# Decoder layer on one core: another order of the steps on all four engines

## The diff under test

The steps and their count are the same; their order in the body differs on TensorE, ScalarE, VectorE and GpSimd, and the waits and bank numbers follow it. VectorE's body, cut to what moved:

```diff
                 step.restart()
                 if ahead:
                     if where != "fill":
+                        query_sums(i + 1, 0)
+                if here:
+                    choose_sides(i, 1)
+                    turn_to_guess(i, 1, 0)
+                    keep_top(i, 0)
+                if ahead:
+                    if where != "fill":
                         key_sums(i + 1, 0)
-                    if where != "fill":
-                        query_sums(i + 1, 0)
+                if here:
+                    search(i, 1, 0)
                 if ahead:
                     if where != "fill":
                         temperature(i + 1)
+                if behind:
+                    cross_max(i - 1)
+                if here:
+                    turn_to_guess(i, 1, 1)
                 if behind:
                     cross_scale(i - 1)
...
                     search(i, 2, 0)
+                    keep_top(i, 1)
                 if behind:
                     cross_statistics(i - 1, 1 - p)
                 if here:
-                    keep_top(i, 1)
                     turn_to_guess(i, 2, 1)
+                    search(i, 2, 1)
                 if ahead:
                     if where != "fill":
                         key_sums(i + 1, 1)
                 if here:
-                    search(i, 2, 1)
                     set_threshold(i, 2)
                     choose_sides(i, 3)
                     turn_to_guess(i, 3, 0)
                     turn_to_guess(i, 3, 1)
-                if behind:
-                    ffn_statistics(i - 1, 1 - p)
...
                     set_threshold(i, 3)
                     keep_top(i, 3)
+                if behind:
+                    ffn_statistics(i - 1, 1 - p)
...
                     search(i + 1, 0, 1)
+                    set_threshold(i + 1, 0)
                 if here:
                     mixing(i, p)
-                if ahead:
-                    choose_sides(i + 1, 1)
-                    set_threshold(i + 1, 0)
-                    turn_to_guess(i + 1, 1, 0)
-                    turn_to_guess(i + 1, 1, 1)
-                    keep_top(i + 1, 0)
-                    search(i + 1, 1, 0)
-                if here:
-                    cross_max(i)
```

GpSimd's body: `norm1` goes from the head of the next body to the end of this one, `normalise` stands right behind each `norms`, and the adapter map's residual additions go behind unit 2's first scaling:

```diff
                 if ahead:
                     if where != "fill":
                         norms(i + 1, 1)
-                if behind:
-                    add_x2(i - 1, 0, 1 - p)
-                if ahead:
                     if where != "fill":
                         normalise(i + 1, 1)
-                if behind:
-                    add_x2(i - 1, 1, 1 - p)
                 if here:
                     scale_probs(i, 1, 1)
                     scale_probs(i, 2, 0)
+                if behind:
+                    add_x2(i - 1, 0, 1 - p)
+                if here:
                     scale_probs(i, 2, 1)
+                if behind:
+                    add_x2(i - 1, 1, 1 - p)
```

On ScalarE the copies of a unit's scores and their sign sums stand ahead of the unit's exponentials (for unit 0 and unit 1), where they stood behind them:

```diff
+                    copy_scores(i, 0, 0) ... signs(i, 0, 1)
                 if behind:
+                    take_probs(i - 1, 2, 1, 1)
                 if here:
                     take_value(i, 1, p)
+                        exps(i, 0, 0)
```

More of the change, by code:

```diff
@@ L331, in decoder_layer @@
         LAST_BELOW = float(2 * (KEEP - WINDOW) - S)
-        FILL_BANK = (None, 0, 3, 1, 2, 0, 3, 1, 0, 1, 3, 0, 3, 2, 3, 1, 0)
+        FILL_BANK = (None, 2, 3, 0, 1, 2, 3, 0, 2, 3, 2, 0, 3, 1, 0, 3, 2)
         TURNED, BIASED, FILLED = 6, 10, 16
[L335 to L352, removed]
-        BANK_CT = 2
[L354 to L359, removed]
+        BANK_XT = (3, 3)
+        BANK_Q = (0, 0)
+        BANK_K = (2, 1)
+        BANK_G = (3, 2)
+        BANK_V = (2, 0)
+        BANK_QT = (1, 1)
+        BANK_KT = (3, 0)
+        BANK_U = (3, 1)
+        BANK_O = (1, 2)
+        BANK_X1T = (1, 0)
+        BANK_XV = (3, 0)
+        BANK_X2T = (3, 1)
+        BANK_F = (3, 0)
+        BANK_TMP = 3
+        BANK_KM = 0
+        BANK_KF = 3
+        BANK_RM = 2
+        BANK_CA = 3
+        BANK_CT = 2
+        BANK_CS = 3
+        BANK_P2 = 3
+        BANK_PC = 3
+        BANK_CN = (2, 1, 3, 1)
+        BANK_AT = (0, 3, 3, 2)
+        BANK_TP = ((2, 0, 2, 1), (0, 3, 3, 0), (0, 3, 2, 2), (2, 0, 3, 2))
         x_v = x.rearrange("b (t p) d -> b p t d", p=P)
@@ L920, in body @@
                     if where != "first":
+                        queries_to_16(i, 1)
+                    if where != "first":
                         take_key_sums(i)
                 if behind:
+                    take_probs(i - 1, 1, 1, 1)
                     exps(i - 1, 3, 0)
                 if here:
-                    if where != "first":
-                        take_key_moments(i)
+                    take_value(i, 0, p)
+                if behind:
+                    exps(i - 1, 3, 1)
+                if here:
                     if where != "first":
                         take_row_means(i)
-                    take_value(i, 0, p)
                     if where != "first":
@@ L957, in body @@
                         signs(i, 0, 1)
+                if behind:
+                    take_probs(i - 1, 2, 1, 1)
+                if here:
                     take_value(i, 1, p)
+                    if where != "first":
+                        exps(i, 0, 0)
                 if behind:
+                    take_attended(i - 1, 2)
                     take_probs(i - 1, 3, 0, 0)
@@ L963, in body @@
                     take_probs(i - 1, 3, 1, 1)
+                if here:
+                    if where != "first":
+                        exps(i, 0, 1)
+                if behind:
                     take_out(i - 1, 0, 1 - p)
+                    take_attended(i - 1, 3)
                 if here:
-                    exps(i, 1, 0)
-                if behind:
-                    take_attended(i - 1, 3)
+                    copy_scores(i, 1, 0)
                 if ahead:
@@ L972, in body @@
                 if here:
-                    copy_scores(i, 1, 0)
-                    exps(i, 1, 1)
+                    signs(i, 1, 0)
+                if behind:
+                    take_out(i - 1, 1, 1 - p)
+                if here:
+                    copy_scores(i, 1, 1)
                 if ahead:
@@ L977, in body @@
                         take_x(i + 1, 1)
-                if behind:
-                    take_out(i - 1, 1, 1 - p)
                 if here:
-                    signs(i, 1, 0)
-                    copy_scores(i, 1, 1)
+                    take_unsure(i, 0)
+                if ahead:
+                    if where != "fill":
+                        take_query(i + 1, 0)
+                if here:
                     signs(i, 1, 1)
@@ L996, in body @@
                     take_ctx(i - 1)
+                if here:
+                    exps(i, 1, 0)
+                    exps(i, 1, 1)
+                if behind:
                     take_a(i - 1)
@@ L1012, in body @@
                         take_query(i + 1, 1)
+                if behind:
+                    take_cross_probs(i - 1)
                 if here:
                     take_probs(i, 0, 0, 0)
+                    copy_scores(i, 2, 1)
                 if behind:
@@ L1022, in body @@
                 if here:
-                    take_probs(i, 0, 1, 0)
-                    exps(i, 2, 0)
+                    take_probs(i, 0, 1, 1)
                 if behind:
                     take_cross_value(i - 1, 1, 1 - p)
+                if ahead:
+                    if where != "fill":
+                        take_keys(i + 1, 0, 1 - p)
                 if here:
                     take_unsure(i, 1)
+                    copy_scores(i, 3, 0)
+                    signs(i, 3, 0)
                 if ahead:
@@ L1032, in body @@
                 if here:
-                    exps(i, 2, 1)
+                    copy_scores(i, 3, 1)
+                if ahead:
+                    if where != "fill":
+                        take_gate(i + 1, 0, 1 - p)
                 if behind:
@@ L1036, in body @@
                 if here:
-                    copy_scores(i, 3, 0)
+                    signs(i, 3, 1)
+                if ahead:
+                    if where != "fill":
+                        keys_to_16(i + 1, 0)
+                if here:
+                    take_attended(i, 0)
                 if behind:
                     take_x2(i - 1, 1)
[L1040 to L1043, removed]
+                if ahead:
+                    if where != "fill":
+                        take_gate(i + 1, 1, 1 - p)
                 if behind:
@@ L1048, in body @@
                     if where != "fill":
-                        take_gate(i + 1, 0, 1 - p)
+                        take_queries(i + 1, 0)
                 if here:
[L1051 to L1054, removed]
+                    take_unsure(i, 2)
             setup()
@@ L1093, in _ @@
             signs(0, 0, 1)
+            exps(0, 0, 0)
+            exps(0, 0, 1)
             take_gate(0, 0, 0)
```

(109 more changed lines are left out.)

391 lines of the change are left out of this document (135 added, 256 removed).

## The program it belongs to

```python
def heads(y):
    return y.reshape(B, S, H, dh).transpose(0, 2, 1, 3)
q = heads(x @ Wq + bq); k = heads(x @ Wk + bk); v = heads(x @ Wv + bv)
qn = q / jnp.maximum(jnp.linalg.norm(q, axis=-1, keepdims=True), 1e-12)   # kn likewise
scores = jnp.einsum('bhqd,bhkd->bhqk', qn, kn) / temp[:, None, None, :]
vals, idx = jax.lax.top_k(scores, max(1, S // 4))
w = jax.nn.softmax(vals, axis=-1)          # put back at idx, zeros elsewhere: attn
out = (attn @ v) @ Wo + bo
x = _layernorm(x + gate * out + (1.0 - gate) * x)      # gate = sigmoid(x @ Wg + bg)
x = _layernorm(x + softmax((x @ xWq + xbq) @ (ctx @ xWk + xbk).T) @ (ctx @ xWv + xbv))
x = _layernorm(x + einsum('k,kod,bsd->bso', weights, W[ids], x) + einsum('k,ko->o', weights, b[ids]))
```

## The kernel as it stood

| | before |
|---|---|
| median of 3 runs | 3402.09 us (3393.69 to 3403.3) |
| the profiled execution | 3392.61 us, span 3390.8 us |
| TensorE busy | 2904.1 us (86%) |
| VectorE busy | 2867.4 us (85%) |
| ScalarE busy | 2130.9 us (63%) |
| GpSimd busy | 1656.8 us (49%) |
| mean granted TensorE clock | 0.943 |
| first and last `cross_max` start (one a batch, 32) | 193.9 and 3347.5 us |

### Profiler output for the unedited kernel

One profiled execution on the slowest core, in us unless ns is written; L12 is line 12 of the kernel. 1 busy time (PEld: TensorE's weight loads), 2 busy tenths in 40 slices (PEclk: granted clock), 3 DMA queues, 4 the chain that ended last, 5 costly groups with the idle time before them and its releaser, 6 DMA issues. The chain is left out here.

```text
span 3390.8 us, 60163 instructions
## 1 busy us (share of the span) xinstructions
PE 2904.1 (86%) x16154; PEld 1599.2 (47%) x16154; DVE 2867.4 (85%) x10113; ACT 2130.9 (63%) x5970; POOL 1656.8 (49%) x2285
## 2 busy tenths in 40 slices
PE   7799989988998789988888899899988989889845
PEld 4445455544555344554444554445444445445423
DVE  5898889889898888988888888888888889889982
ACT  3666667655666556666666667666666766566641
POOL 3355545545554355544555455555544555445423
PEclk9899999999899899999998999999999999999977
DMA  6000000000000000000000000000000000000000
GB/s 214 8 17 23 23 24 23 21 5 23 23 23 21 4 23 23 23 21 5 24 23 23 24 20 11 17 23 23 23 24 20 5 23 24 23 20 17 4 17 13
DMA packets 43717, 80.57 MB, mean 24 GB/s; under 512 B 3914, under 2 KB 12106, under 8 KB 43186
## 3 DMA queue, kind: packets, MB, share of 16 engines
q1 hardware_dynamic: 41682, 69.18, 6.2%
q0 software_dynamic: 1504, 5.77, 0.5%
HBM read 58.16 MB, written 16.78 MB: 22 GB/s over the span
## 5 line engine op out<-in xcount | busy, mean ns | idle before, releaser
L523 POOL TENSOR_SCALAR probs<-probs,kept_inv 128x256 f32<-128x256 f32 x1024 | 484.6, 493 | 865.2 <-DVE kept_inv L1902 865.2
L1864 DVE SCALAR_TENSOR_TENSOR probs<-scores,threshold,probs 128x256 f32<-128x256 f32 x1011 | 441.9, 500 | 115.4 <-ACT probs L801 52.2
L826 ACT ACTIVATE probsT<-work_ps 128x512 f32<-128x512 f32 x512 | 291.2, 597 | 283.8 <-PE work_ps L1116 246.1
L1815 DVE TENSOR_SCALAR near<-scores,flip 128x256 int32<-128x256 int32 x1024 | 457.3, 515 | 3.4
L1116 PE MATMUL work_ps<-ident,probs 128*128 128x128 f32 x2072 | 327.7, 297 | 137.2 <-POOL probs L523 83.8
L791 ACT ACTIVATE scores<-score_ps,neg_guess 128x256 f32<-128x256 f32 x1024 | 396.4, 484 | 58.2 <-DVE kept_inv L1902 46.2
L811 ACT ACTIVATE near<-scores 128x256 f32<-128x256 f32 x1024 | 413.2, 424 | 12.3 <-DVE nearest L1831 10.4
L1827 DVE MATCH_REPLACE8 near<-nearest,near 128x256 f32<-128x256 f32 x1024 | 406.9, 407 | 0.0
L1823 DVE MAX8 nearest<-near 128x8 f32<-128x256 f32 x1024 | 358.3, 411 | 6.3 <-DVE near L1815 4.7
L1831 DVE MAX8 nearest<-near 128x8 f32<-128x256 f32 x1024 | 357.0, 410 | 0.0
L490 POOL TENSOR_TENSOR inv_norm<-sumsq,minus_half 128x32 f32<-128x32 f32 x64 | 350.6, 5478 | 5.3
(11 more groups left out here) (173 smaller groups left out, 5455.6 us busy)
## 6 DMA issues: line engine op xcount, KB each, us to landing
x_in<-in_x_dram SPq DMA_DIRECT2D x32, 512.0 KB, 4.0
x_res<-in_x_dram SPq DMA_DIRECT2D x32, 512.0 KB, 4.6
out_dram<-rows SPq DMA_DIRECT2D x32, 512.0 KB, 3.1
c_sb<-in_ctx_dram SPq DMA_DIRECT2D x32, 256.0 KB, 2.7
rows<-in_L_ffn_W_dram SPq DMA_DIRECT2D x8, 512.0 KB, 4.8
gate_t<-in_L_ffn_W_dram SPq DMA_DIRECT2D x3, 512.0 KB, 3.3
v_sb<-in_L_ffn_W_dram SPq DMA_DIRECT2D x3, 512.0 KB, 5.8
w_q<-in_L_attn_Wq_dram POOLq DMA_DIRECT2D x1, 1024.0 KB, 8.6
```

Of the source, the lines that this page charges most:

```text
L523: pool.tensor_scalar(probs[:, s % 2, h, j], probs[:, s % 2, h, j], kept_inv[:, s % 2, n:n + 1], 1.0, ALU.mult, ALU.mult).then_inc(s_pr, 1)
L826: act.activation(probsT[:, h, 2 * a:2 * a + 2], W[BANK_TP[s][2 * h + a]][:].rearrange("p (h k n) -> p h k n", h=2, k=NT), ACT.Copy).then_i ...
L1815: last = dve.tensor_scalar(near[:, h, j].bitcast(I32), scores[:, r, h, j].bitcast(I32), flip[:, r, n:n + 1].bitcast(I32), None, ALU.bitwis ...
L1864: step.mark(dve.scalar_tensor_tensor(out=probs[:, r, h, j], in0=scores[:, r, h, j], scalar=threshold[:, r, k:k + 1], in1=probs[:, r, h, j] ...
```

## Forecast, written ahead of the run

TensorE and VectorE were taken to share the limit, with only idle time and contention winnable. About 2 us a period over 31 periods gave 3402 - 62 = 3340 us, range 3255 to 3435 us.

## On the chip

Change in run time: -3.2%.

| | before | after |
|---|---|---|
| median | 3402.7 us (4 runs, 3393.69 to 3403.84) | 3289.67 us (4 runs, 3278.84 to 3296.75) |
| ratio after / before | | 0.9675, 95% interval 0.9657 to 0.9694 |
| span of the profiled execution | 3390.8 us | 3287.7 us |
| TensorE busy / idle | 2904.1 / 486.7 us | 2865.3 / 422.4 us |
| VectorE busy / idle | 2867.4 / 523.4 us | 2715.1 / 572.6 us |

A forecast was written before the change was run, and what follows sets the result against it.

The forecast's parts named there:

- Each of two engines is idle for about 12 us a period: TensorE and VectorE, busy 86% and 85%, each idle about 12 us of a 101.7 us period; only idle time and contention winnable.
- VectorE's 3.55 us ahead of the key sums: VectorE's wait for the next batch's key squares, 3.55 us a period, addressed by putting other steps ahead of the key sums.
- TensorE's 3.15 us ahead of turning the queries: TensorE's 3.15 us wait before turning the next batch's queries, addressed by turning them earlier.
- VectorE's 3.15 us for the sign sums: VectorE's 3.15 us wait for unit 0's sign sums, addressed by ScalarE summing the signs before the exponentials.
- TensorE's 3.21 us for the scaled cross-attention rows: TensorE's 3.21 us wait for those rows, addressed by placing a transpose of unit 0 before that step.
- The flips lose up to 4.4 us when the residual additions move: Unit 3's eight key flips, 6.57 us against 2.19 us elsewhere: up to 4.4 us freed if they no longer meet GpSimd.
- A third of TensorE's stalls, about 2 us a period: Credited share of TensorE's 3.21 + 3.15 = 6.4 us: about 2 us over 31 periods, 62 us.
- The strongest way to slower: Each batch waits 1.5 us more for GpSimd's scaled probabilities than it wins: 3449 us; chance of slower by over 0.3%: 0.25.

## Afterwards

### Why the prediction was right on the side and short on the size

The main cause of the measured 113 us (3402.7 to 3289.67 us) is contention between VectorE and GpSimd that the new order avoids. Unit 3's eight key flips took 6.57 us a batch beside GpSimd's normalisation and residual additions, and take 2.19 us now, beside GpSimd's power step (the inverse norms, one instruction of 5.46 us on 128 x 32), which does not slow them. All flips together went from 457.3 to 307.0 us, which is all of VectorE's saving but 2 us. Three runs show that this time is on the path. With the changed kernel's unit 3 flips made three times over and nothing else changed, VectorE was busy 215 us longer and the kernel 161 us slower, 0.75 us for each. With additions of GpSimd put back onto those flips the kernel took 3427.9 us, 135 us more than with the same additions beside them; this run also put the cross-attention statistics and a key sum of VectorE back to their old places, and that sum then waited 90 us for ScalarE. In the old order, moving the two residual additions off the flips, and the adapter map's statistics with them, took 62 us of flips and 43 us of time.

Contention is not the whole. In the old order, two moves of VectorE alone took unit 3's flips from 208.6 to 73.1 us in all and won nothing (3403.83 against 3397.4 us). And with unit 0's masking and what goes with it on VectorE put back in the changed kernel, it took 3359.87 us, only 38 us less than the kernel before, though its flips took 319 us. The periods tell the two apart. A plain period went from 94.0 to 90.6 us, and to 90.8 us with the masking put back: there the shorter flips and the new orders are enough. A period with a return to the loop's head went from 101.5 to 97.9 us, but to 103.2 us with the masking put back: there the gain hangs on the new place of the masking, without which TensorE stalls for 3.3 us and its granted clock is 0.50 for 13.7 us of such a period and not for 6.8.

At 0.75 us each the 150 us of flips are worth 113 us. That this is just the measured gain is luck in part: the price comes from adding time, and the added flips lengthened a plain period by 7.6 us and one with a restart by 2.6 us, where the change shortened both by about 3.5 us.

What the prediction said, point by point:

- *Each of two engines is idle for about 12 us a period, so only idle time and contention can be won.* Right in kind. The 12 us mix two kinds of period: a plain one had 7.3 us of idle time on TensorE and 8.7 on VectorE, one with a loop restart 11.3 and 15.3. The split was not foreseen: VectorE's idle time rose from 523 to 573 us, so the net gain on it is contention alone.
- *VectorE's 3.55 us ahead of the key sums and TensorE's 3.15 us ahead of turning the queries are addressed.* Wrong. Both bore the releaser "issue" and came 13 times in 32 batches: they are the restart of the loop, at the first step of each engine's body. The change put another step first and the waits went with it (43.7 to 41.8 us, and 39.4 to 46.7 us).
- *VectorE's 3.15 us for the sign sums goes.* The wait fell from 108.2 to 46.3 us in all, and VectorE's wait for the count of unsure rows rose from 11.2 to 105.2 us. It moved.
- *TensorE's 3.21 us for the scaled cross-attention rows goes.* Right: 46.6 to 12.2 us. With unit 0's masking and what goes with it put back on VectorE alone, this wait returned (55.7 us) and the changed kernel lost 70 us, nearly all in the periods with a loop restart. On the old order the same move took the wait to 17.4 us and cost 0.5%.
- *The flips lose up to 4.4 us when the residual additions move.* The size was right, (208.6 - 70.2) / 32 = 4.3 us for unit 3's flips and 4.7 us for all, the reason half right. With the additions (and the adapter map's statistics) moved away the flips kept 395 us, as the normalisation still met them. The rest came from the key sums placed behind the second search, which push the power step onto the flips: with them and the same statistics moved, and the additions left, unit 3's flips were down to 73.1 us.
- *A third of TensorE's stalls, about 2 us a period, is credited.* This is the term that was mis-sized: 113 / 31 = 3.65 us a period was won. The sum credited a third of TensorE's two listed stalls, one of them not removable, and left the 4.4 us of contention out of it, though that was the only listed item that removes work time and not a wait. Priced at even three quarters it would have given 3.3 us.
- *The strongest way to slower: unit 0's scaled probabilities reach TensorE late.* This did not happen in the full change (83.8 to 36.6 us of that wait). With VectorE's masking moved alone on the old order, the kernel was 0.5% slower, but that wait hardly grew (89.3 us); TensorE's wait for GpSimd's normalised rows did, from 20.0 to 62.6 us.

The parts do not add. Relative to the changed kernel, putting the contention back costs 135 us and putting the masking back 70 us, together more than the 113 us won. And the new orders of VectorE and GpSimd over the old ones of TensorE and ScalarE were 3.8% slower than the kernel before. The orders of the four engines are one set. That the new order of TensorE and ScalarE is needed for the late power step is an inference: TensorE starts the key moments 3.7 and 5.3 us after the normalisation ends (batches without and with a restart) where it took 8.3 and 11.9 us, and the two VectorE moves that shield the flips, made without it, brought the next batch's norms 3.7 us later and won nothing. Which single step of TensorE or ScalarE carries this was not tried.

The Trainium skill, in "SBUF — State Buffer", "SBUF: two separate sides", says that VectorE in a two-port mode and GpSimd share one port pair as an exclusive lock, held for a whole instruction. The trace agrees for the normalisation: the one flip of a batch that met it most took 1.945 us on the mean of 32, and the normalisation itself 1.95 us, against 0.345 us with GpSimd at rest. That the flips run in a two-port mode no run shows. The trace does not agree for the power step: 368 flips mostly beside it had a mean of 0.348 us, though it is one instruction of 5.46 us.

### What to carry to other kernels

Before crediting a stall, look at what it is: a wait with the releaser "issue" that occurs once per loop iteration on the first step of the body belongs to the loop and follows whatever is put first. Price a TensorE stall with the clock behind it: here the return of one of 3.3 us made a period 5.3 us longer. Compare the durations of one instruction over its instances (here 0.30 to 2.0 us for the same flip); where they differ by what GpSimd does at the same moment, lay the fast VectorE steps beside a GpSimd instruction that computes long on little data (here the power of 128 x 32), and check that the move does not make the next stage's input late. In a strict-order pipeline try an order as a whole, for the parts can each be neutral or worse alone.

### What the runs showed of the hardware that was not expected

Mean duration of one 128 x 256 int32 flip on VectorE in the kernel before, by the GpSimd instruction that overlapped it longest: none 0.345 us (442 flips), the 128 x 1024 multiplication of the normalisation 1.945 us (32), the 128 x 512 residual addition 0.885 us (120), the 128 x 256 scaling 0.473 us (273). In the kernel after, beside the power of 128 x 32: 0.348 us (368). A loop restart costs each of TensorE and VectorE about 3.3 us of its own idle time, and the period that holds it is 7.3 us longer than a plain one (97.88 against 90.55 us) with 3.1 us more TensorE busy time for the same work (89.28 against 86.14 us). The granted clock was 0.50 for 6.8 us of such a period and for none of a plain one (medians).
